# A copy of x threaded through a graph-network kernel: fewer chunks in the edge stage, loads two ahead instead of three

## The chip, the cores and the metric

The kernel runs on one core of one Trainium2 chip. The metric is the device time of one execution in microseconds (us); the median of three runs of the kernel before is 634.72 us (633.71 to 638.59).

## The reference, cut to what matters

`x` has 10000 rows of 512 float32 numbers; there are 2500 edges, each with a source row `src` and a destination row `dst`. Two layers follow each other, and each adds its result to `x`:

```
h = relu(layernorm(x))
x = x + L0(h, src, dst, ...)     # messages of edges, summed per src row
h = relu(layernorm(x))
x = x + L1(h, [src, dst], ...)   # attention over edges, softmax per dst row; ends with "... @ Wo.T + bo"
return x
```

Only rows that are some edge's `src` or `dst` get more than a constant. Every other row of the output is `x` plus the bias `bo` of the second layer. So the kernel does two things: it works on 2500 edges (padded to 2560, 20 tiles of 128), and it copies all of `x`, with `bo` added, to the output. Rows that the layers touch are written over the copy later.

## The kernel before, in words

The edge work runs in four stages, one after another, each written as a loop of steps with the five instruction queues (TensorE, VectorE, ScalarE, GpSimd, SyncE) in lock-step by semaphores:

1. **The sorts.** The edges are ranked by `src` and by `dst`. VectorE ends them with the ranks (L1156).
2. **The edge stage** (`step_a`, steps 0 to 24 of each queue). For each tile of 128 edges, GpSimd gathers the rows of `x` (L493), VectorE and ScalarE normalise them, TensorE multiplies, VectorE makes the message tile `Pt` (L1248), and GpSimd scatters `Pt` to a sorted place in DRAM, `psort` (L498). A step starts on VectorE with the statistics of a gathered tile (L1227). The GpSimd queue of step t issues the gather of tile t + 4, then the scatter of tile t - 5, then two or three small scatters of the sorted keys: `skey` in steps 0 to 7, `drec` in steps 8 to 15.
   `Pt` has two buffers: VectorE may write one again (and ScalarE its first 128 columns, L714) only when the scatter of two tiles before has landed.
3. **The sums** (`step_b`). Sorted tiles come back, are summed per row on TensorE, and go through the first layer's end and the second layer's first matmuls. GpSimd gathers the old rows of `x`, fills and reads a lookup table.
4. **The attention** (`step_c`).

The copy of `x` is threaded through the first three. `x` is seen as 128 partitions of 40000 numbers, cut into 40 chunks of 1024 columns (512 KB each; the last one is 64 columns wide). For a chunk, SyncE issues a load (`base_load`, L409), an engine adds the bias (`add_bias`, L357), and SyncE issues a store (`base_store`, L414):

- Chunks 0 to 11 (`FIRST` = 12) are added by GpSimd beside the sorts, before its first work of the edge stage.
- Chunks 12 to 27 (`IN_A` = 16) are added by VectorE in steps 1 to 16 of the edge stage, behind the four instructions that make `M` (L1263 to L1266) and ahead of the next step's statistics.
- Chunks 28 to 39 (`REST` = 12) are added by GpSimd in steps 2 to 13 of the sums.

Through the first 28 chunks four buffers are in use (`BR` = 4): two called `base` and two that lie in `hs_o`. In the sums only the two `base` buffers are. SyncE takes its queue in order: `base_load(c + LEAD)` with `LEAD` = 3 waits until the store of the chunk that had that buffer before, c - 1, has landed; only then does SyncE come to `base_store(c)`. The same queue carries, in the edge stage, the loads of three weight matrices (1 MB each, steps 2, 4 and 6) and the loads of the sorted keys (L404, steps 11 and 17).

ScalarE waits ahead of the sums for the stores of the last four chunks of the edge stage, since `hs_o` is used there; GpSimd waits ahead of the attention for the stores of the last two chunks.

Of the kernel before, what the change touches and what calls it, by code (L numbers as in the profile page):

```python
# [31 lines left out]
NCH = -(-FLAT // CH)  # L32
FIRST = 12
IN_A = 16
AHEAD = 4
# [6 lines left out]
REST = NCH - FIRST - IN_A  # L42
BR = 4
LEAD = 3
EPS = 1e-5
# [24 lines left out]
def chunk_buffer(c):  # L70

    return c % BR if c < FIRST + IN_A else c % 2


# [39 lines left out]
def gnn_kernel(nc, x, src_cols, edge_cols, f_t, rcut_cols, r_cols,  # L114
# [25 lines left out]
    with ctx:  # L140
# [95 lines left out]
        qs, ks = qk[:, 0, :], qk[:, 1, :]  # L236
# [138 lines left out]
        def _(sp_):  # L375
# [46 lines left out]
            def step_a(tau, b):  # L422
                if 2 <= tau < IN_A + 2 - LEAD:
                    base_load(FIRST + LEAD + tau - 2)
                if 2 <= tau < IN_A + 2:
                    base_store(FIRST + tau - 2, v_base, tau - 1)
                if isinstance(tau, int) and tau in (2, 4, 6):
# [17 lines left out]
            def step_b(tau, b):  # L445
                q = 1 - b
                if real(tau):
                    wait(eng, bp_st, tau - 1)
                    eng.dma_start(Pt[b][:, :], psort[bass.ds(G * tau, P), :]).then_inc(b_P[b], 16)
                if 0 <= tau - 1 < REST:  # L450
                    base_load(FIRST + IN_A + tau - 1)
                if 0 <= tau - 2 < REST:
                    base_store(FIRST + IN_A + tau - 2, g_base, FIRST + tau - 1)
                if tau == 6:
# [25 lines left out]
        def _(eng):  # L480
# [81 lines left out]
            def step_b(tau, b):  # L562
                if real(tau + AHEAD):
                    wait(eng, bv_x1, tau - 1)
                    rows_to_slot(tau + AHEAD)
                if 0 <= tau - 2 < REST:
                    add_bias(eng, FIRST + IN_A + tau - 2, g_base)
                for t in spread(tau, NT // 2):
                    scatter(table, srow_i[:, t:t + 1], slot_i[:, t:t + 1], N, g_table)
                if tau == NT // 2:  # L570
                    eng.wait_ge(g_table, 16 * NT)
                for t in spread(tau - NT // 2, NT // 2):
                    gather(td[:, t:t + 1], table, dx_i[:, t:t + 1], N, g_look)
                    gather(ts[:, t:t + 1], table, ds_i[:, t:t + 1], N, g_look)
# [491 lines left out]
        def _(eng):  # L1066
# [156 lines left out]
            def step_a(tau, b):  # L1223
# [33 lines left out]
                if real(tau - 2):  # L1257
# [9 lines left out]
                        w[3].unsqueeze(1).broadcast_to([P, 3, C]), ALU.mult, ALU.mult).then_inc(av_M, 1)  # L1267
                if 1 <= tau <= IN_A:
                    add_bias(eng, FIRST + tau - 1, v_base)
                if tau == 2:  # L1270
# [247 lines left out]
```

## Time and profile before

| what | value |
|---|---|
| median of three runs | 634.72 us (633.71 to 638.59) |
| the profiled execution, its own time | 637.27 us |
| its span, first to last instruction | 635.5 us |
| TensorE, VectorE, ScalarE, GpSimd busy | 77%, 72%, 37%, 56% of the span |
| mean granted TensorE clock | 0.905 of full speed |
| hardware queue (SyncE's DMAs): bytes, share of 16 engines | 68.60 MB, 35.2% |
| software queue (GpSimd's indirect DMAs): bytes, share | 41.63 MB, 21.7% |

In the trace VectorE is DVE, GpSimd is POOL, ScalarE is ACT, TensorE is PE and SyncE's queue is SP or SPq. L357 is line 357 of the kernel. Busy shares are means over four stages with different limits, so the text below reads each stage by itself. In the trace the ranks of the sorts are made at about 72 us, the edge stage runs from there to about 224 us, the sums to about 420 us, the attention to the end.

### The profile page before, as it was taken

To read this page: it belongs to the slowest core of one execution; us is meant where nothing else is said; L and a number is where in the kernel's file an instruction comes from. 1 tells how busy PE (TensorE), PEld (TensorE's weight loads), DVE (VectorE), ACT (ScalarE), POOL (GpSimd) and SP (SyncE) were. 2 spreads that over 40 slices of the span, in tenths; PEclk is the share of its full clock that TensorE was granted. 3 is DMA by queue.
4 is the path that set the end of the run, shared out by engine and by line. 5 is a ranking of instruction groups with operands and counts; after the bars stand their busy time and mean duration, and the time that the engine had idled before them with its cause. 6 is when DMAs were issued, how large, how long until landed. Compare 5 with 4: busy or idle time off the path is not lost.

```text
span 635.5 us, 8120 instructions
## 1 busy us (share of the span) xinstructions
PE 486.9 (77%) x2265; PEld 276.9 (44%) x2265; DVE 455.6 (72%) x1239; ACT 234.6 (37%) x500; POOL 353.8 (56%) x320
## 2 busy tenths in 40 slices
PE   6779485546388756887888998636799999999971
PEld 2656254435266643443444444312345444454430
DVE  8647877647568936676776666736899999999850
ACT  0635443445235733333334434212343333433210
POOL 2654677756443255654787677038667656564210
PEclk9989778777689958999999999876899999999997
DMA  5866778987776155899966437235345433442000
GB/s 127 288 180 188 232 232 329 289 195 157 189 210 240 51 171 209 250 259 297 293 228 215 151 125 273 89 115 158 128 160 161 128 119 109 132 135 90 28 30 10
DMA packets 43946, 110.75 MB, mean 174 GB/s; under 512 B 10808, under 2 KB 11764, under 8 KB 43370
## 3 DMA queue, kind: packets, MB, share of 16 engines
q1 hardware_dynamic: 26622, 68.60, 35.2%
q0 software_dynamic: 17280, 41.63, 21.7%
q8 instruction: 19, 0.31, 0.2%
q14 instruction: 25, 0.20, 0.1%
HBM read 63.81 MB, written 52.02 MB: 182 GB/s over the span
## 4 chain that ended last, share of the span: by engine, by line
PE 41%; DMA 16%; DVE 15%; issue 7%; ACT 5%; POOL 2%; SPq 0%; POOLq 0%; DVEq 0%; ACTq 0%
PE bank L967 16%; PE bank L1044 11%; DMA out_dram<-base 6%; DMA out_dram<-hs_o 5%; PE bank L1059 3%; PE bank L986 3%; ACT hs_o L753 2%; DMA Pt<-psort_scratch 2%; PE bank L978 2%; DVE st L1357 2%; DVE xg L1364 2%; POOL skey_scratch L498 2%; ACT hs_o L771 2%; DVE near L1305 2%; DMA psort_scratch<-Pt,rank_s 1%
## 5 line engine op out<-in xcount | busy, mean ns | idle before, releaser
L967 PE MATMUL bank<-WT,hT 128*128 128x512 f16 x480 | 111.2, 382 | 9.0 <-issue 7.5
L1044 PE MATMUL bank<-WA,hs_o 128*128 128x512 f32 x160 | 74.0, 605 | 2.9 <-ACT hs_o L771 1.2
L967 PEld LDWEIGHTS bank<-WT,hT 128*128 128x128 f16 x480 | 46.1, 99 | 60.8 <-issue 12.1
L967 PE MATMUL bank<-WT,M 128*128 128x512 f16 x240 | 60.5, 406 | 7.0 <-DVE M L1450 6.7
L357 POOL TENSOR_TENSOR base<-base,bo_rot 128x1024 f32<-128x1024 f32 (+1 forms) x18 | 40.4, 2243 | 13.5 <-DMA base<-x_dram 13.2
L498 POOL DMA_INDIRECT psort_scratch<-Pt,rank_s x20 | 21.1, 1054 | 46.1 <-DVE Pt L1248 44.3
L1044 PEld LDWEIGHTS bank<-WA,hs_o 128*128 128x128 f32 x160 | 28.8, 190 | 33.4 <-issue 28.7
L493 POOL DMA_INDIRECT XO<-x_dram,sx_i x20 | 20.6, 1032 | 37.9 <-DVE XO L1343 29.4
L967 PEld LDWEIGHTS bank<-WT,M 128*128 128x128 f16 x240 | 24.8, 109 | 35.2 <-issue 14.5
L498 POOL DMA_INDIRECT out_dram<-WA,drow_i x20 | 20.1, 1005 | 31.6 <-DVE WA L1457 27.1
L935 PE MATMUL bank<-WA,M 128*128 128x128 f32 x120 | 22.7, 339 | 17.7 <-DVE Pt L1248 17.5
L493 POOL DMA_INDIRECT WT<-x1c_scratch,td x20 | 21.4, 1070 | 19.4 <-DMA x1c_scratch<-XO 13.6
L978 PE MATMUL bank<-ident,hs_o 128*128 128x128 f32 x80 | 13.5, 293 | 22.6 <-ACT hs_o L753 22.6
L606 POOL TENSOR_TENSOR WT<-WT,bo_sb 128x512 f32<-128x512 f32 x20 | 25.5, 1275 | 6.5 <-DVE WA L1457 6.0
L935 PEld LDWEIGHTS bank<-WA,M 128*128 128x128 f32 x120 | 19.4, 241 | 21.2 <-issue 21.2
L1331 DVE SCALAR_TENSOR_TENSOR hT<-bank,hT 128x512 f16<-128x512 f32 x20 | 13.8, 690 | 20.4 <-ACT hT L730 20.4
L753 ACT ACTIVATE hs_o<-XO,nb,rstd 128x512 f32<-128x512 f32 x20 | 16.3, 813 | 30.5 <-DVE nb L1317 30.5
L748 ACT ACTIVATE std<-mv,eps 128x1 f32<-128x1 f32 x20 | 5.9, 295 | 56.0 <-DVE mv L1359 56.0
L1248 DVE SCALAR_TENSOR_TENSOR Pt<-bank,ur,Dr 128x128 f32<-128x128 f32 x60 | 18.0, 381 | 11.8 <-DMA psort_scratch<-Pt,rank_s 10.3
L493 POOL DMA_INDIRECT base<-kv_scratch,ts x10 | 10.0, 1004 | 27.4 <-DVE vw_f L1446 16.1
L498 POOL DMA_INDIRECT skey_scratch<-key_f,rank_s x20 | 21.7, 1086 | 6.1 <-issue 5.8
L917 PE MATMUL bank<-hT,WA 128*128 128x512 f32 x40 | 24.9, 710 | 0.0
(264 smaller groups left out, 1318.7 us busy)
## 6 DMA issues: line engine op xcount, KB each, us to landing
base<-x_dram SPq DMA_DIRECT2D x25, 512.0 KB, 5.3
out_dram<-base SPq DMA_DIRECT2D x25, 512.0 KB, 4.8
hs_o<-x_dram SPq DMA_DIRECT2D x14, 512.0 KB, 5.1
out_dram<-hs_o SPq DMA_DIRECT2D x14, 512.0 KB, 5.9
Pt<-psort_scratch SPq DMA_DIRECT2D x20, 256.0 KB, 3.5
x1c_scratch<-XO SPq DMA_DIRECT2D x20, 256.0 KB
kv_scratch<-xg SPq DMA_DIRECT2D x20, 256.0 KB, 3.2
kv_scratch<-vw_f SPq DMA_DIRECT2D x20, 256.0 KB, 3.3
```

What stands on the lines that cost most here:

```text
L357: eng.tensor_tensor(v, v, bo_rot[:, 0:w].unsqueeze(1).broadcast_to([P, k, w]), ALU.add)\
L493: eng.indirect_dma_start(out=dst, out_offset=None, in_=src, in_offset=bass.IndirectOffsetOnAxis(ap=idx, axis=0), bounds_check=rows - 1, oo ...
L498: eng.indirect_dma_start(out=dst, out_offset=bass.IndirectOffsetOnAxis(ap=idx, axis=0), in_=src, in_offset=None, bounds_check=rows - 1, oo ...
L606: eng.tensor_tensor(xb[t % XR], xd[t % XR], bo_sb[:, :], ALU.add).then_inc(cg_y, 1)
L753: eng.activation(hs[q], XO[:, t, :], ACT.Relu, bias=nb[q][:, 1:2], scale=rstd[q][:, 1:2]).then_inc(bs_hs, 1)
L917: eng.matmul(banks[2][:, :], w_v_sb[:, :], hT[b][:, C:5 * C], start=True, stop=True)\
L935: eng.matmul(banks[4][:, i * C:(i + 1) * C], M[q][:, 3 + i, :], wvb[:, :], start=True, stop=True)
L967: last = eng.matmul(bank[:, :], h_parts[:, a, k * C:(k + 1) * C], w_parts[w][:, c, k, :], start=(k == 0 and i == 0), stop=(k == 3 and i == 2))
L978: last = eng.transpose(banks[4][:, k * C:(k + 1) * C], hs[b][:, k * C:(k + 1) * C], ident[:, :])
L986: eng.matmul(banks[q][:, :], mask[q][:, :], Pt[q][:, :], start=True, stop=True).then_inc(bp_cum, 1)
L1044: last = eng.matmul(banks[7][:, :], oT[q][:, k * C:(k + 1) * C], wo_sb[:, k, :], start=(k == 0), stop=(k == 3))
L1059: eng.matmul(banks[4][:, :], mask[b][:, :], vw[b][:, 0:D], start=True, stop=True)
```

## The change

`FIRST` becomes 17, `IN_A` 10, and so `REST` becomes 13; `LEAD` becomes 2. In the edge stage VectorE adds a chunk at every second step (1, 3, ..., 19); SyncE issues its store, and the load of the chunk two further on, one step later. In the sums the 13 chunks stand in steps 2, 3, 4, 6, 7, 9, 10, 11, 13, 14, 16, 17 and 18, each loaded one step ahead.

```diff
-FIRST = 12
-IN_A = 16
+FIRST = 17
+IN_A = 10
...
-LEAD = 3
+LEAD = 2
...
+def chunk_of_step(first, apart, n, tau):
+
+    ks = [k for k in range(n) if first + int(apart * k) == tau]
+    return ks[0] if ks else None
+
+
+def chunk_of_a(tau):
+
+    return chunk_of_step(1, 2, IN_A, tau)
+
+
+def chunk_of_b(tau):
+
+    return chunk_of_step(2, 1.4, REST, tau)
...
             def step_a(tau, b):
-                if 2 <= tau < IN_A + 2 - LEAD:
-                    base_load(FIRST + LEAD + tau - 2)
-                if 2 <= tau < IN_A + 2:
-                    base_store(FIRST + tau - 2, v_base, tau - 1)
+                k = chunk_of_a(tau - 1)
+                if k is not None:
+                    if k + LEAD < IN_A:
+                        base_load(FIRST + LEAD + k)
+                    base_store(FIRST + k, v_base, k + 1)
...
-                if 0 <= tau - 1 < REST:
-                    base_load(FIRST + IN_A + tau - 1)
-                if 0 <= tau - 2 < REST:
-                    base_store(FIRST + IN_A + tau - 2, g_base, FIRST + tau - 1)
+                k = chunk_of_b(tau + 1)
+                if k is not None:
+                    base_load(FIRST + IN_A + k)
+                k = chunk_of_b(tau)
+                if k is not None:
+                    base_store(FIRST + IN_A + k, g_base, FIRST + k + 1)
...
-                if 0 <= tau - 2 < REST:
-                    add_bias(eng, FIRST + IN_A + tau - 2, g_base)
+                k = chunk_of_b(tau)
+                if k is not None:
+                    add_bias(eng, FIRST + IN_A + k, g_base)
...
-                if 1 <= tau <= IN_A:
-                    add_bias(eng, FIRST + tau - 1, v_base)
+                k = chunk_of_a(tau)
+                if k is not None:
+                    add_bias(eng, FIRST + k, v_base)
```

## Rows read from the trace of the kernel before

**Rows 1.** Chain of waits, edge stage: start us, us, what it waited in
```profile
116.26 5.72 DMA out_dram<-base
...
181.82 6.46 DMA out_dram<-hs_o
188.30 5.20 DMA hs_o<-x_dram
```

**Rows 2.** SyncE's waits, 72 to 200 us: in total, times, longest us
```profile
SPq L409 <- DMA out_dram<-hs_o: 51.4, 8, 10.6
SPq L409 <- DMA out_dram<-base: 49.8, 7, 13.5
```

**Rows 3.** Timeline of VectorE, edge stage: start us, us, instruction [idle before <-releaser]
```profile
130.31 0.91 DVE L1248 SCALAR_TENSOR_TENSOR Pt<-bank,ur,Dr 128x128 f32<-128x128 f32 x3 [5.50 <-DMA psort_scratch<-Pt,rank_s]
...
187.06 1.23 DVE L357 TENSOR_TENSOR hs_o<-hs_o,bo_rot 128x1024 f32<-128x1024 f32 x1 [1.11 <-DMA hs_o<-x_dram]
...
190.06 0.89 DVE L1248 SCALAR_TENSOR_TENSOR Pt<-bank,ur,Dr 128x128 f32<-128x128 f32 x3
...
195.41 0.68 DVE L1227 BATCH_NORM_STATS2 st<-XO 128x6 f32<-128x512 f32 x1
...
199.38 0.68 DVE L1227 BATCH_NORM_STATS2 st<-xg 128x6 f32<-128x512 f32 x1
...
223.37 0.90 DVE L1248 SCALAR_TENSOR_TENSOR Pt<-bank,ur,Dr 128x128 f32<-128x128 f32 x3 [1.03 <-ACT Dr L711]
```

**Rows 4.** Timeline of GpSimd, edge stage
```profile
71.97 1.02 POOL L493 DMA_INDIRECT XO<-x_dram,xidx  x1
...
129.38 1.05 POOL L493 DMA_INDIRECT XO<-x_dram,xidx  x1 [0.30 <-issue]
...
175.11 0.99 POOL L498 DMA_INDIRECT psort_scratch<-Pt,rank_s  x1 [4.12 <-DVE Pt L1248]
```

**Rows 5.** GpSimd's waits, 130 to 181 us: in total, times, longest us
```profile
POOL psort_scratch L498 <- DVE Pt L1248: 16.1, 5, 4.3
```

**Rows 6.** DMA issues: count, median us from issue to landing
```profile
psort_scratch<-Pt,rank_s POOLq DMA_INDIRECT x20, 5.6
```

**Rows 7.** Timeline of GpSimd beside the sorts
```profile
32.99 2.34 POOL L357 TENSOR_TENSOR base<-base,bo_rot 128x1024 f32<-128x1024 f32 x1
...
42.62 2.34 POOL L357 TENSOR_TENSOR hs_o<-hs_o,bo_rot 128x1024 f32<-128x1024 f32 x1 [3.08 <-DMA hs_o<-x_dram]
...
69.48 2.34 POOL L357 TENSOR_TENSOR hs_o<-hs_o,bo_rot 128x1024 f32<-128x1024 f32 x1 [2.93 <-DMA hs_o<-x_dram]
```

**Rows 8.** Timeline of SyncE beside the sorts: load, store, next load
```profile
38.44 0.33 SPq L409 DMA_DIRECT2D hs_o<-x_dram  x1
38.81 0.43 SPq L414 DMA_DIRECT2D out_dram<-hs_o  x1
43.80 0.33 SPq L409 DMA_DIRECT2D hs_o<-x_dram  x1
```

**Rows 9.** Windows: us, five engines' busy us, clock, DMA share, GB/s
```profile
16.00:20.00 4.00, 1.78 (x16) 1.33 (x14) 3.21 (x4) 2.04 (x2) 0.00 (x0) 1.00 1.02 364
...
49.00:60.00 11.00, 11.00 (x82) 6.80 (x81) 8.23 (x14) 5.70 (x10) 4.97 (x3) 1.00 0.65 191
```

**Rows 10.** Timeline of VectorE, end of the sorts
```profile
70.22 1.63 DVE L1156 TENSOR_SCALAR rank_s<-src_count 128x20 int32<-128x20 f32 x1
71.77 0.16 DVE L1156 TENSOR_SCALAR rank_d<-dst_count 128x20 int32<-128x20 f32 x1
```

**Rows 11.** Timeline of VectorE, sums: one instruction in three steps
```profile
329.94 0.74 DVE L1364 SCALAR_TENSOR_TENSOR xg<-bank,descale,bk_sb 128x512 f32<-128x512 f32 x1
...
338.71 0.74 DVE L1364 SCALAR_TENSOR_TENSOR xg<-bank,descale,bk_sb 128x512 f32<-128x512 f32 x1
...
346.84 0.74 DVE L1364 SCALAR_TENSOR_TENSOR xg<-bank,descale,bk_sb 128x512 f32<-128x512 f32 x1
```

**Rows 12.** Timeline of GpSimd, start of the attention
```profile
409.34 1.15 POOL L493 DMA_INDIRECT WT<-x1c_scratch,td  x1 [13.64 <-DMA x1c_scratch<-XO]
```

## The prediction

> **What bounds the kernel now.** I read first the chain of waits, the list that follows the last instruction back to what released it. From 116 to 193 us it is hardly an engine at all: it goes from one store of a chunk to the next [rows 1]. Eight links "DMA out_dram<-..." stand there (the first and the last are shown), then a load. The reader should see that the copy of x, which nobody needs before the end, sets the pace of the edge stage.
>
> Then SyncE's own waits: in that stage its loads (L409) waited 51.4 + 49.8 = 101.2 us for stores to land [rows 2]. With LEAD 3 and four buffers the load of chunk c + 3 waits for the store of c - 1, which SyncE issued one place earlier. So every chunk costs a whole landing, nothing overlaps, and the load reaches VectorE late, which holds the next step's statistics.
>
> Third, the timeline of VectorE. A step with no chunk takes 199.38 - 195.41 = 3.97 us [rows 3]; the chain from 116.26 to 188.30 needs 9.0 us for each of its eight links [rows 1]. In front of an add of a chunk VectorE stood idle for the load, 1.11 us in the one shown [rows 3]. Fourth, GpSimd, which decides what is left when the copy is gone. From 71.97 to 129.38 us it issues 44 indirect DMAs back to back, 57.41 / 44 = 1.305 us each, with no wait but its own issue [rows 4]. After that it waits 16.1 us in five places for VectorE's `Pt` [rows 5]. So the first nine steps are bound by GpSimd's list and steps 9 to 16 by the copy. Only the second part can be won, and all that GpSimd starts later is lost in full.
>
> **Part 1, the adds beside the sorts: 17 for 12.** They stand in GpSimd's queue ahead of that list. Before, the last add starts at 69.48 and ends at 71.82 [rows 7], just as the ranks, for which GpSimd waits as well, are made (71.77 + 0.16 = 71.93, [rows 10]). What do five more cost? With the old pace the answer is 5 times the store's round trip: a store issued at 38.81 lets the load go at 43.80, 4.99 us, plus 0.37 between the two issues, 5.36 [rows 8]; the last add would end at 71.8 + 26.8 = 98.6. With LEAD 2 the load waits for a store issued two places earlier, so two stores and two loads are in flight. The pace then has three lower ends:
> - GpSimd alone: 2.34 + 0.2 = 2.5 us.
> - One buffer's round: load 42.62 - 38.44 = 4.2, add 2.34, store 5.0, issues 0.8, in all 12.3 us for four buffers, 3.1 us a chunk [rows 7, 8].
> - The DMA engines: at a share of 0.65 they move 191 GB/s, so some 294 GB/s at a full share; a chunk moves 1.05 MB in and out, 3.6 us. The loads at the start reached 364 GB/s, 2.9 us [rows 9].
>
> I take 3.3, between the round and the scaled share. The add of chunk 4 starts at 32.99 [rows 7], and this stays, since its load waits for the first store in both kernels. Twelve more starts at 3.3 and one add: 33.0 + 39.6 + 2.3 = 74.9 us. So GpSimd's list starts d = 3 us later; the ends are d = 0 (the ranks hold it at 71.9 anyway) and d = 26.8.
>
> The adds also meet VectorE. While an add runs, a VectorE instruction can stretch: the first rank took 1.63 us beside the add that ended at 71.82, the second, right after it, 0.16 [rows 7, 10]. Denser adds will hit more of these at the end of the sorts. I cost it at nothing, because they end with the adds, and GpSimd waits for both; if that cover fails it is one add, 2.3 us. The Trainium skill (SBUF — State Buffer, section SBUF: two separate sides) says that GpSimd and VectorE share a port pair as an exclusive lock, and whichever holds it blocks the other for the whole instruction; by that rule, with which these two rows agree, the ranks could come one add later than I count, which is that same 2.3 us.
>
> **Part 2, the edge stage: 10 chunks for 16.** SyncE's load now follows a store that was issued two chunks, four steps, earlier. At some 6 us a step that is over 20 us for a wait that was 13.5 at its longest [rows 2], so neither the load nor VectorE's add should wait. VectorE's adds themselves (10 for 16, 1.2 us each, [rows 3]) hide: steps of 4.0 and 5.2 us alternate, under GpSimd's 4 or 5 instructions, 5.2 to 6.5 us. The loads of the sorted keys stand behind chunk stores in SyncE's queue; those come sooner as well.
>
> What binds then is GpSimd. Its scatter of step 15 stood at 175.11 [rows 4]. Take out the 16.1 us of waits that lie before it and add d: 175.1 - 16.1 + 3.0 = 162.0. That scatter must land before VectorE's `Pt` of step 16: 1.0 + 5.6 us [rows 6] and 0.3 for the rest, 168.9. Before, this `Pt` began at 190.06 [rows 3]. So the gain, if GpSimd never waits, is 24.1 - d = 21.1 us.
>
> It will wait somewhat. `Pt` has two buffers, so a scatter, its landing and the next `Pt` (1.0 + 5.6 + 0.9 = 7.5 us) must fit in two GpSimd steps, 11.8 us. They do, by 4 us, but a landing can be late: VectorE waited 5.50 us for one at 130 us [rows 3], beside the weights and the chunks. The weights still come, and now earlier in the steps, since SyncE is no longer behind. I put this at w = 3 us, between 0 and the 16.1 of before.
>
> The rest of the stage (190.06 to 223.37, [rows 3]) I move as a block. It loses one late chunk in step 16 and gets two adds of 1.2 us in steps 17 and 19, which cancels. Late next there is the load of the `dst` keys, which needs GpSimd's last key scatter in step 15; I cost it at nothing, since SyncE reaches it without the stores of four chunks, and if it is late that is part of w.
>
> **Part 3, the sums.** A step with a full add takes 338.71 - 329.94 = 8.77 us, the next one, whose add is 64 columns, 346.84 - 338.71 = 8.13 [rows 11]. So a full chunk costs 0.64 us. Before there are 11 full ones here, after there are 12: +0.6. The last adds move from step 13 to step 18, into steps in which GpSimd has four lookups (5.2 us) and now an add (2.5 us): 7.7 against a step of 8.1, which fits. Three more steps with lookups carry an add, so GpSimd ends the stage some 7 us later; it waits 13.64 us at the start of the attention [rows 12], which covers that. If it didn't, the attention would start up to 1 us late for each us beyond. SyncE's stores wait for these adds with `kv` stores queued behind; those have two buffers, cost nothing.
>
> **The sum.** -24.1 + 3.0 + 3.0 + 0.6 = -17.5 us. The profiled execution took 637.27, so it would be 619.8; it stood 2.6 us over the median of the runs. Against that median, 634.72 - 17.5 = 617.2 us.
>
> **Rivals.**
> 1. *The copy gets to the DMA's full rate.* Then the adds end with the ranks, d = 0, and with less left over w = 1: -24.1 + 1 + 0.6 = -22.5, 612.2 us. For it: the 364 GB/s. Against: a single load took 4.2 us. The Trainium skill (DMA: Bandwidth & Descriptors, Anatomy of one DMA) fits, on the GpSimd path, 2.0 us plus bytes over 436 GB/s, an estimate of 3.2 us for half a megabyte, by which GpSimd's 2.5 us would be the pace; the trace, with 4.2 and 5.0 us on the other path, does not agree. Chance 0.17.
> 2. *The wait moves to the scatters.* If landings like the one behind the 5.50 us become usual, each of the steps 9 to 16 loses a little over 1 us, w = 11: -24.1 + 3 + 11 + 0.6 = -9.5, 625.2 us. For it: the wait of 5.50 us. Against: half the chunk traffic leaves exactly these steps. Chance 0.20.
> 3. *Slower: the adds keep their old pace* (another wait on SyncE, or landings that grow as more DMAs are in flight). The place is GpSimd's queue ahead of the first gather, and from there every us counts in full. At 5.36 us, d = 26.8: -24.1 + 26.8 + 3 + 0.6 = +6.3, 641 us. It turns from gain to loss where d = 20.5, the last add ending at 92.3, a pace of (92.3 - 2.3 - 33.0) / 12 = 4.75 us. Against it: the rule that made the 5.36 is gone, and the DMA engines are at 0.65. Chance 0.06.
>
> **How the numbers follow.** The forecast, 617.2 us, has 0.57; its own range, pace 3.1 (d = 0.7) with w = 2 to pace 3.6 (d = 6.7) with w = 5, is 614 to 623. With rivals 1 and 2 the range is 610 to 628; outside lie rival 3 and the far ends of w. About 1%, 6.3 us, is what runs of this kernel can tell from no change (their spread is 4.9 us). Faster by more than that: forecast, rival 1 and most of rival 2, 0.87. Within: the rest of rival 2 and half of rival 3, 0.10. Slower: 0.03.
>
> **What would show it.** Part 1: the last GpSimd add beside the sorts ends near 75 us. Part 2: in the chain the links "DMA out_dram<-..." of the edge stage are gone and GpSimd's instructions stand there; SyncE's 101 us of waits for stores shrink to those beside the sorts; VectorE has no idle time in front of L357; GpSimd's waits for `Pt` are some 3 us before its step 15; the last `Pt` of the stage is near 206. Part 3: 12 steps of 8.8, the rest 8.1, and a wait of about 7 us where 13.64 stood. The prediction is wrong if the adds end past 85 us, or if VectorE or ScalarE wait for scatters in most steps.

## The result and the profile after

The changed kernel took 618.39 us in the median of four runs (617.29 to 619.63), the kernel before 636.65 us (633.71 to 639.50) on the same chip at the same time: a ratio of 0.9714, with a 95% interval of 0.9657 to 0.9771. The profiled execution took 617.91 us, its span is 616.0 us, 19.5 less than before. Chips differ in what the same kernel takes on them (before: 644.58 on one, 638.28 on another), so below ratios within one chip are compared, and places in a trace. The profiled execution of e10 below took 619.33 us at a granted clock of 0.903, where the kernel's other three took 610.0 to 613.9 at 0.916 to 0.923, so its trace is read only up to step 16 of the edge stage.

In the traces after, the lines have moved: `add_bias` is L373, loads and stores of chunks are L425 and L430, gathers and scatters L512 and L517, the statistics L1247, `Pt` L1268 (ScalarE's part L734), the ranks L1176, the marked instruction of the sums L1385.

The chain of waits of the changed kernel in the edge stage (start us, us, what it waited in):

```profile
99.22 1.18 POOL XO L512
...
100.71 6.62 DMA psort_scratch<-Pt,rank_s
...
119.31 7.99 DMA psort_scratch<-Pt,rank_s
...
155.48 9.57 DMA psort_scratch<-Pt,rank_s
```

Where links "DMA out_dram<-..." stood [rows 1] there is none. GpSimd's gathers and scatters stand there, and between them landings of scatters of `Pt`, of up to 9.57 us.

The waits of the changed kernel from 72 to 200 us, by engine (in total, times, longest us):

```profile
SPq L430 <- DVE base L373: 59.5, 5, 16.0
SPq L430 <- DVE hs_o L373: 43.4, 5, 11.0
SPq L425 <- DMA out_dram<-hs_o: 1.6, 1, 1.6
...
POOL psort_scratch L517 <- DVE Pt L1268: 17.9, 6, 3.3
...
DVE Pt L1268 <- DMA psort_scratch<-Pt,rank_s: 19.0, 5, 7.5
...
ACT Pt L734 <- DMA psort_scratch<-Pt,rank_s: 28.7, 7, 9.4
```

The same waits of VectorE and ScalarE in the kernel before:

```profile
DVE Pt L1248 <- DMA psort_scratch<-Pt,rank_s: 10.3, 3, 5.5
...
ACT Pt L714 <- DMA psort_scratch<-Pt,rank_s: 20.0, 4, 7.5
```

SyncE's 101.2 us behind stores [rows 2] are 1.6 us. It still waits for as long, but now its stores wait for VectorE's adds: SyncE is early instead of late, and no add of the stage waits for it any more. What has grown stands in the last two lines: VectorE and ScalarE each wait 8.7 us more than before for scatters of `Pt` to land. Whether that costs time is asked below (e3, e4).

The timeline of GpSimd in the changed kernel, first beside the sorts, then at the end of its list and at the start of the attention (start us, us, instruction, idle before it and its releaser):

```profile
32.44 4.63 POOL L373 TENSOR_TENSOR base<-base,bo_rot 128x1024 f32<-128x1024 f32 x2
...
70.42 2.34 POOL L373 TENSOR_TENSOR base<-base,bo_rot 128x1024 f32<-128x1024 f32 x1 [1.58 <-DMA base<-x_dram]
72.91 1.02 POOL L512 DMA_INDIRECT XO<-x_dram,xidx  x1
...
78.19 1.92 POOL L517 DMA_INDIRECT skey_scratch<-key_f,rank_s  x1 [0.30 <-issue]
...
155.48 1.03 POOL L517 DMA_INDIRECT psort_scratch<-Pt,rank_s  x1 [0.31 <-issue]
...
160.73 0.99 POOL L517 DMA_INDIRECT psort_scratch<-Pt,rank_s  x1 [0.31 <-issue]
...
389.77 1.16 POOL L512 DMA_INDIRECT WT<-x1c_scratch,td  x1 [10.55 <-DMA x1c_scratch<-XO]
```

Twelve adds lie between the starts at 32.44 and 70.42: (70.42 - 32.44) / 12 = 3.17 us a chunk, where it was a full round trip of a store before [rows 7, 8]. GpSimd's list starts at 72.91 for 71.97, and its scatter of step 15 stands at 160.73 for 175.11 [rows 4]; up to there no wait is longer than 0.4 us, and the 17.9 us of waits for `Pt` all lie behind it. One of its scatters, at 78.19, takes 1.92 us where most take 1.0; the next fence has what stood beside it.

The timeline of VectorE in the changed kernel:

```profile
71.12 1.68 DVE L1176 TENSOR_SCALAR rank_s<-src_count 128x20 int32<-128x20 f32 x1
72.71 0.16 DVE L1176 TENSOR_SCALAR rank_d<-dst_count 128x20 int32<-128x20 f32 x1
...
78.02 1.22 DVE L373 TENSOR_TENSOR base<-base,bo_rot 128x1024 f32<-128x1024 f32 x1
...
165.13 0.90 DVE L1268 SCALAR_TENSOR_TENSOR Pt<-bank,ur,Dr 128x128 f32<-128x128 f32 x3 [3.08 <-DMA psort_scratch<-Pt,rank_s]
167.49 1.22 DVE L373 TENSOR_TENSOR base<-base,bo_rot 128x1024 f32<-128x1024 f32 x1
...
170.48 0.89 DVE L1268 SCALAR_TENSOR_TENSOR Pt<-bank,ur,Dr 128x128 f32<-128x128 f32 x3
...
204.52 0.90 DVE L1268 SCALAR_TENSOR_TENSOR Pt<-bank,ur,Dr 128x128 f32<-128x128 f32 x3 [1.22 <-ACT Dr L731]
...
230.93 0.72 DVE L1385 SCALAR_TENSOR_TENSOR xg<-bank,descale,bk_sb 128x512 f32<-128x512 f32 x1
...
395.83 0.75 DVE L1385 SCALAR_TENSOR_TENSOR xg<-bank,descale,bk_sb 128x512 f32<-128x512 f32 x1 [2.89 <-PE bank L987]
```

No add of a chunk has idle time in front of it any more (two are shown, at 78.02 and 167.49). `Pt` of step 16 is at 170.48 for 190.06, the last one at 204.52 for 223.37 [rows 3]. From there the two kernels hardly differ. To the first gather of the attention it is 389.77 - 204.52 = 185.25 us, before 409.34 - 223.37 = 185.97; from that gather to the end of the span 226.2 us in both. So the gain of 19.5 us in the span was made before 170.5 us (19.6), the rest of the edge stage gave back 0.7, the sums returned 0.7.

The DMA's load in a window of the changed kernel (us, five engines' busy us, clock, DMA share, GB/s):

```profile
49.00:60.00 11.00, 11.00 (x82) 6.80 (x81) 8.27 (x13) 5.60 (x9) 8.53 (x4) 1.00 0.97 360
```

From 49 to 60 us the DMA engines were busy for 0.65 and moved 191 GB/s [rows 9]; now it is 0.97 and 360 GB/s. The rate grew by 1.88, the share by 1.49. In five other traces with the same adds beside the sorts (e3, e5, e10 to e12) this window has 306 to 327 GB/s at 0.91 to 0.94.

### The profile page after: what moved, and what is told of

Read it like the earlier page. It is cut to its first block, busy times and chain, and to the rows that moved or that the text cites. A ratio compares the mean times of both kernels' runs of the same rounds, so it can differ in the third digit from the quotient of the medians.

```text
span 616.0 us, 8120 instructions
## 1 busy us (share of the span) xinstructions
PE 482.6 (78%) x2265; PEld 272.3 (44%) x2265; DVE 449.2 (73%) x1233; ACT 234.2 (38%) x500; POOL 367.9 (60%) x326
## 4 chain that ended last, share of the span: by engine, by line
PE 43%; DVE 16%; issue 10%; DMA 6%; ACT 6%; POOL 4%; POOLq 0%; DVEq 0%; SPq 0%
PE bank L987 16%; PE bank L1064 11%; DMA psort_scratch<-Pt,rank_s 4%; PE bank L1079 3%; PE bank L1006 3%; ACT hs_o L773 3%; DVE st L1378 2%; PE bank L998 2%; DVE xg L1385 2%; ACT hs_o L791 2%; POOL skey_scratch L517 2%; DVE near L1326 1%; PE bank L1045 1%; DVE near L1329 1%; PE bank L955 1%
## 5 line engine op out<-in xcount | busy, mean ns | idle before, releaser
L987 PE MATMUL bank<-WT,hT 128*128 128x512 f16 x480 | 112.8, 386 | 8.2 <-issue 6.8
L373 POOL TENSOR_TENSOR base<-base,bo_rot 128x1024 f32<-128x1024 f32 (+1 forms) x22 | 50.1, 2281 | 10.5 <-DMA base<-x_dram 10.1
L1064 PEld LDWEIGHTS bank<-WA,hs_o 128*128 128x128 f32 x160 | 28.7, 189 | 33.5 <-issue 28.7
L512 POOL DMA_INDIRECT XO<-x_dram,sx_i x20 | 21.3, 1067 | 35.7 <-DVE XO L1364 29.5
L955 PE MATMUL bank<-WA,M 128*128 128x128 f32 x120 | 20.7, 317 | 27.0 <-DVE Pt L1268 27.0
L517 POOL DMA_INDIRECT out_dram<-WA,drow_i x20 | 20.1, 1006 | 31.6 <-DVE WA L1478 27.1
L517 POOL DMA_INDIRECT psort_scratch<-Pt,rank_s x20 | 21.2, 1059 | 28.7 <-DVE Pt L1268 25.0
L1268 DVE SCALAR_TENSOR_TENSOR Pt<-bank,ur,Dr 128x128 f32<-128x128 f32 x60 | 18.0, 382 | 20.9 <-DMA psort_scratch<-Pt,rank_s 19.0
L512 POOL DMA_INDIRECT WT<-x1c_scratch,td x20 | 21.4, 1072 | 16.3 <-DMA x1c_scratch<-XO 10.5
L955 PEld LDWEIGHTS bank<-WA,M 128*128 128x128 f32 x120 | 17.7, 221 | 30.1 <-issue 30.1
L512 POOL DMA_INDIRECT base<-kv_scratch,ts x10 | 10.1, 1005 | 27.6 <-DVE vw_f L1467 16.1
L517 POOL DMA_INDIRECT skey_scratch<-key_f,rank_s x20 | 21.4, 1068 | 6.1 <-issue 5.2
L517 POOL DMA_INDIRECT out_dram<-XO,srow_i x20 | 21.1, 1054 | 6.0 <-issue 6.0
```

Of the source, the lines that this page charges most:

```text
L373: eng.tensor_tensor(v, v, bo_rot[:, 0:w].unsqueeze(1).broadcast_to([P, k, w]), ALU.add)\
L512: eng.indirect_dma_start(out=dst, out_offset=None, in_=src, in_offset=bass.IndirectOffsetOnAxis(ap=idx, axis=0), bounds_check=rows - 1, oo ...
L517: eng.indirect_dma_start(out=dst, out_offset=bass.IndirectOffsetOnAxis(ap=idx, axis=0), in_=src, in_offset=None, bounds_check=rows - 1, oo ...
L955: eng.matmul(banks[4][:, i * C:(i + 1) * C], M[q][:, 3 + i, :], wvb[:, :], start=True, stop=True)
L987: last = eng.matmul(bank[:, :], h_parts[:, a, k * C:(k + 1) * C], w_parts[w][:, c, k, :], start=(k == 0 and i == 0), stop=(k == 3 and i == 2))
L1064: last = eng.matmul(banks[7][:, :], oT[q][:, k * C:(k + 1) * C], wo_sb[:, k, :], start=(k == 0), stop=(k == 3))
```

## The experiments

The theory was the prediction's: the wait for stores is taken out by the loads being two ahead, GpSimd's list of indirect DMAs then binds the edge stage, every microsecond by which that list starts later or lasts longer is lost in full, and some 3 us go to late landings. The rivals: the gain is that of fewer chunks in the edge stage, not of the loads; or the copy's traffic still delays what matters. By the record, runs e1 to e4 and, later, e10 to e12 were on one chip (before there 644.58 us, median of 19 runs, and 644.19, median of 7), so that e12, the changed kernel, is the measure for all of these; e5 to e8 were on another (before 638.28, median of 7), with e5 as their measure.

Across chips one stretch is compared: from GpSimd's first gather of the edge stage to VectorE's `Pt` of step 16. In the changed kernel it is 170.48 - 72.91 = 97.6 us; by the forecast, with w = 0, it is 168.9 - 3.0 - 72.0 = 93.9. With 12 adds (e1) the first two gathers of that list, of tiles 2 and 3, are issued ahead of the ranks; they take 2.6 us, which is added to e1's stretch where it is compared.

**e1: the loads alone.** The kernel before with one number changed.

```diff
-LEAD = 3
+LEAD = 2
```

> The kernel before with LEAD 2 in place of 3 and nothing else: 12 chunks beside the sorts, 16 in the edge stage, one at every step. Theory (the order of load and store on SyncE held the edge stage, the number of chunks in it did not): the adds beside the sorts end near 57 us, GpSimd starts at 72 us with the ranks, the last Pt of the stage comes near 206 us and the time is 617 to 623 us. Rival (the traffic of a chunk in every step is what held it): landings of scatters grow past 10 us, VectorE and ScalarE wait for them in most steps, the last Pt stays after 214 us and the time is 627 to 634 us.

Measured: 621.39 us, ratio 0.9652 (0.9586 to 0.9719). Its GpSimd beside the sorts, and its waits from 72 to 200 us:

```profile
55.88 2.35 POOL L357 TENSOR_TENSOR hs_o<-hs_o,bo_rot 128x1024 f32<-128x1024 f32 x1 [1.01 <-DMA hs_o<-x_dram]
58.38 1.02 POOL L493 DMA_INDIRECT XO<-x_dram,xidx  x1
...
72.88 1.00 POOL L493 DMA_INDIRECT XO<-x_dram,xidx  x1 [12.18 <-DVE rank_s L1156]
74.18 1.01 POOL L498 DMA_INDIRECT skey_scratch<-key_f,rank_s  x1 [0.30 <-issue]
```

```profile
SPq L409 <- DMA out_dram<-hs_o: 8.4, 2, 5.4
SPq L409 <- DMA out_dram<-base: 6.4, 3, 3.6
...
DVE Pt L1248 <- DMA psort_scratch<-Pt,rank_s: 16.6, 7, 6.5
```

With all 16 chunks left in the edge stage, SyncE's waits for stores fall from 101.2 to 14.8 us, and the whole gain is there: the changed kernel on this chip (e12) has 620.80 us, 0.9642. The stretch is longer, though. From the third gather it is 175.18 - 72.88 = 102.3 us, with the 2.6 of the first two 104.9. The rival's sign, landings past 10 us, is there as well (up to 14.4 us from a scatter to the `Pt` that waits for it), but not the time that went with it. The last add ends at 58.2, two gathers follow, and the ranks release GpSimd at 72.88: 12 us in which it does nothing, and into which the change puts five more adds, ahead of those two gathers.

**e2: the split alone.** The changed kernel with its loads three ahead again.

```diff
-LEAD = 2
+LEAD = 3
```

> The changed kernel with LEAD 3: 17 chunks beside the sorts, 10 in the edge stage at every second step, but each load waits for the store one place ahead. Theory (GpSimd's list starts when the adds end, and from there every us counts): the adds keep 5.4 us a chunk and end near 99.6 us, 26.8 us later than with LEAD 2, and the time is 640 to 645 us, slower than the kernel before. Rival (GpSimd's list has slack, the edge stage is held by other waits): at most half of the 26.8 us comes through, under 632 us.

Measured: 645.13 us, ratio 1.0020 (0.9981 to 1.0058). The end of its adds, and a line of SyncE's waits from 72 to 200 us:

```profile
91.00 2.34 POOL L373 TENSOR_TENSOR hs_o<-hs_o,bo_rot 128x1024 f32<-128x1024 f32 x1 [2.98 <-DMA hs_o<-x_dram]
96.44 2.34 POOL L373 TENSOR_TENSOR base<-base,bo_rot 128x1024 f32<-128x1024 f32 x1 [3.10 <-DMA base<-x_dram]
```

```profile
SPq L425 <- DMA out_dram<-base: 42.1, 7, 11.7
```

The adds keep the old pace, 96.44 - 91.00 = 5.44 us, and end at 98.8; this is the prediction's rival 3 built. Fewer chunks in the edge stage give nothing where those added beside the sorts come late. Against e12 on the same chip e2 is 24.3 us slower, and its list starts 98.92 - 75.29 = 23.6 us later: about all of it comes through, as the theory had it. Against the kernel before it was expected to be slower, and the runs show no difference: by the interval between 1.2 us faster and 3.7 slower, where the rival had 6.3 slower. In the traces its last `Pt`, at 233.45, is 10.1 us behind that of the kernel before, but that trace is from runs in which the kernel before took 636.65 us and not 644.58, so why no loss is left stays open.

**e3: no copy in the edge stage.** Chunks 17 to 26 are left out, with their loads, adds and stores.

```diff
 def chunk_of_a(tau):
-    return chunk_of_step(1, 2, IN_A, tau)
+    return None
...
```

> The changed kernel without the ten chunks of the edge stage: chunks 17 to 26 are neither loaded, added nor stored. Theory (GpSimd's list is the bound, the copy costs only a few late landings and two adds behind it): 3 to 6 us less than the changed kernel, 612 to 616 us, with the last Pt near 200 us. Rival (the traffic of the copy still holds the stage): 10 us less or more, under 609 us.

Measured: 612.96 us, ratio 0.9516 (0.9449 to 0.9584). Its chain in the edge stage, VectorE's waits from 72 to 200 us, and the window from GpSimd's first gather to its scatter of step 15 (us, busy us of PE, PEld, DVE, ACT and POOL, clock, DMA share, GB/s):

```profile
132.25 9.07 DMA psort_scratch<-Pt,rank_s
...
155.76 9.37 DMA psort_scratch<-Pt,rank_s
```

```profile
DVE Pt L1269 <- DMA psort_scratch<-Pt,rank_s: 19.1, 7, 6.3
```

```profile
75.86:161.02 85.16, 55.17 (x267) 39.93 (x268) 54.49 (x194) 42.15 (x88) 65.33 (x65) 0.79 0.55 127
```

The same window of the changed kernel:

```profile
72.90:160.72 87.82, 55.03 (x281) 40.76 (x282) 63.81 (x208) 42.81 (x89) 67.97 (x65) 0.81 0.74 218
```

With no chunk moving the landings still take 9 to 10 us, and VectorE waits 19.1 us for them as it did with ten chunks: so most of that is not the copy's work. Yet the stretch falls to 169.43 - 75.87 = 93.6 us, 4 less, and the time to 8.4 us under e1 and 7.8 under the changed kernel (e12) on the same chip. That is more than the theory's 3 to 6 us and less than the rival's 10. The last window shows where: for the same 65 instructions GpSimd is busy 67.97 us in the changed kernel and 65.33 here. Something in the copy makes GpSimd's own instructions longer. e10 and e11 ask what.

**e4: a longer list for GpSimd.** Three small writes of zeros to a row that is zero anyway, in each of its steps 0 to 15.

```diff
+for k in range(3 if tau < 16 else 0):
+    wait(eng, g_pad, 3 * tau + k)
+    eng.memset(zero_row[:, :], 0.0).then_inc(g_pad, 1)
```

> The changed kernel with three small memsets more on GpSimd in each of the steps 0 to 15 of the edge stage, ahead of the key scatters; by the 0.51 us of the same memset at the start of the trace about 1.5 to 1.7 us a step, 24 to 27 us in all on GpSimd. Theory (GpSimd's list is the bound up to step 15): nearly all of it comes through, less some 3 us of slack, 637 to 643 us. Rival (VectorE's and ScalarE's waits for landings are the bound, GpSimd has slack): under 628 us.

Measured: 643.01 us, ratio 0.9995 (0.9963 to 1.0026). One of the paddings in GpSimd's timeline, and the waits from 72 to 200 us:

```profile
156.66 1.66 POOL L570 MEMSET zero_row<- 1x512 f32 x3
```

```profile
DVE Pt L1272 <- DMA psort_scratch<-Pt,rank_s: 38.9, 8, 11.9
...
ACT Pt L738 <- DMA psort_scratch<-Pt,rank_s: 50.8, 9, 13.8
```

Sixteen paddings of some 1.6 us net add 25 us to the list. In the trace the last `Pt` moves by 229.13 - 204.52 = 24.6; in the runs the time is 22 us above e12's on the same chip. The whole gain of the change is gone. GpSimd's waits for `Pt` vanish, those of the other two engines for what GpSimd issues about double. So the list binds the stage as far as it was lengthened, up to step 15, and a VectorE that waits for a landing is mostly a VectorE that is ahead of GpSimd.

**e5: the changed kernel once more,** on the chip of the next three, as their measure.

> The changed kernel as it is, on the chip of the runs beside it, so that they can be compared with it. By its ratio to the kernel before (0.971) it comes 2.9% under the kernel before. If the split into 17, 10 and 13 adds to what LEAD 2 gives, its ratio lies under the 0.965 that LEAD 2 alone reached; if the split gives nothing, the two ratios are within 0.5% of each other.

Measured: 617.63 us, ratio 0.9687 (0.9614 to 0.9759). Its interval holds most of e1's: beyond the loads two ahead, the new split gives nothing that these runs can tell (nor does e12 beside e1, on one chip). The stretch is 173.22 - 73.57 = 99.7 us.

**e6: gathers ahead of the last adds.** In GpSimd's queue the gathers of tiles 2 to 5, which need no ranks, go between the adds of chunks 8 to 11, and out of the head of the list.

```diff
-            eng.wait_ge(v_hid, EP // D + 2)
-            for t in range(2, AHEAD):
-                gather(rows_in[t], x, xidx[:, t:t + 1], N, x_in[t])
...
+                if c == 7:
+                    eng.wait_ge(v_hid, EP // D + 2)
+                if 8 <= c < 12:
+                    t = c - 6
+                    gather(rows_in[t], x, xidx[:, t:t + 1], N, x_in[t])
...
-                if real(tau + AHEAD):
+                if real(tau + AHEAD) and tau >= 2:
```

> The changed kernel with GpSimd's gathers of tiles 2 to 5 put between its adds beside the sorts (after the adds of chunks 8 to 11), ahead of where they stood. Theory (GpSimd's list after the adds is the bound, 1.3 us an entry): the list is 4 entries, 5.2 us, shorter; the adds end 1 to 3 us later, since part of the gathers falls into waits for loads; 2 to 4 us less than the changed kernel. Rival (late landings are the bound now): within 1 us of it.

Measured: 615.26 us, ratio 0.9649 (0.9580 to 0.9717), 2.4 us under e5 (616.87 to 620.20; here 614.55 to 616.22). The last add ends at 76.2, the last `Pt` is at 201.94 (e5: 206.35). Four gathers, 5.2 us, leave the list, and the adds end some 3 us later for it.

**e7: the same with one add less.** e6 with 16 chunks beside the sorts and 14 in the sums.

```diff
-FIRST = 17
+FIRST = 16
...
-    return chunk_of_step(2, 1.4, REST, tau)
+    return chunk_of_step(2, 1.3, REST, tau)
```

> As the run with the early gathers, with 16 chunks beside the sorts and 14 in the sums (steps 2 to 18, 1.3 apart). Theory: the adds end with the ranks, so GpSimd's list starts 1 to 3 us sooner than with 17, and one add more in the sums costs 0.6 us: 3 to 5.5 us less than the changed kernel, the fastest of these. Rival (late landings are the bound): within 1 us of the changed kernel.

Measured: 610.39 us, ratio 0.9556 (0.9485 to 0.9627), 7.2 us under e5, which is more than was expected. GpSimd's timeline at the start of its list:

```profile
73.29 1.02 POOL L517 DMA_INDIRECT skey_scratch<-key_f,rank_s  x1 [0.15 <-issue]
```

The list starts with its first scatter at 73.29, when e5 still has four gathers ahead. The last `Pt` is at 200.42, 5.9 us before e5's. The trace gains 8.0 us in all; why some 2 us of it come behind the edge stage stays open. This is the fastest version that does the whole computation, 4.4% under the kernel before.

**e8: loads two ahead and early gathers, old split.** The edit of e6 made to e1.

> The kernel before with LEAD 2 (12, 16 and 12 chunks, one at every step) and the four gathers early. GpSimd's list starts with the ranks and is 5.2 us shorter. Theory (the list binds): 4 to 5.2 us less than LEAD 2 alone, a ratio to the kernel before near 0.958. Rival (with a chunk in every step the landings bind): no change from LEAD 2 alone, 0.965.

Measured: 613.83 us, ratio 0.9598 (0.9513 to 0.9683). What holds GpSimd:

```profile
74.04 1.01 POOL L498 DMA_INDIRECT skey_scratch<-key_f,rank_s  x1 [14.52 <-DVE rank_s L1158]
```

With 12 adds and the gathers done early, GpSimd waits 14.5 us for the ranks. Two of the four gathers stood ahead of the ranks in e1 already, so the edit takes two entries, 2.6 us, out of the list and not the 5.2 us of the expectation. By these traces, adds put into that gap are free until the ranks; those beyond push the list.

**e9: the adds of the sums in every step.** The changed kernel with its 13 chunks in steps 2 to 14.

```diff
-    return chunk_of_step(2, 1.4, REST, tau)
+    return chunk_of_step(2, 1, REST, tau)
```

> The changed kernel with its 13 chunks of the sums in steps 2 to 14, one at every step, as the kernel before had them; beside the sorts and in the edge stage nothing changes. The question is where the sums lost 0.7 us where 0.6 us more was forecast. Theory (in the step that follows the 1 MB load of wo, a chunk load right behind the Pt load makes the step long; in the changed kernel that step has none): the step of 8.8 us there becomes 10 us again, and the steps from the first to the last L1385 of the stage take 166.5 to 167.5 us instead of 164.9. Rival (the step's length has nothing to do with the chunk): no step near wo over 9.3 us, 164.5 to 165.5 us.

One run: 623.83 us beside 638.83 for the kernel before. From the first to the last of the marked instructions of the sums:

```profile
234.83 0.72 DVE L1385 SCALAR_TENSOR_TENSOR xg<-bank,descale,bk_sb 128x512 f32<-128x512 f32 x1
...
401.97 0.75 DVE L1385 SCALAR_TENSOR_TENSOR xg<-bank,descale,bk_sb 128x512 f32<-128x512 f32 x1 [2.89 <-PE bank L987]
```

That is 167.14 us; spread out it is 395.83 - 230.93 = 164.90 us, and 165.9 in e5. So spreading the same 13 chunks is worth 1.2 to 2.2 us, by a single run. That the excess would lie in one step of 10 us behind the load of a weight matrix did not come: it is smeared over several steps of 9.1 to 10.0 us.

**e10: the transfers without the adds.** In the changed kernel VectorE's ten adds of the edge stage cover 64 columns instead of 1024; the bias of the other columns is left out.

```diff
-            width, r = chunk_width(c), chunk_buffer(c)
+            width, r = (64 if FIRST <= c < FIRST + IN_A else chunk_width(c)), chunk_buffer(c)
```

> The changed kernel, but VectorE's ten adds of the edge stage cover 64 columns instead of 1024 (the bias of the other columns of those chunks is left out); all loads and stores stay. Measure: the stretch from GpSimd's first gather to Pt of step 16 on VectorE, 97.6 us in the changed kernel and 99.7 in its second run, 93.6 without the copy in this stage; and GpSimd's busy time from that gather to its scatter of step 15, 68.0 and 68.8 us against 65.3. Theory: the adds themselves cost, since they hold up GpSimd's instructions and VectorE's next step; then this run stands near the one without the copy, 93.5 to 95 us and 65.3 to 66 us busy, and is 4 to 6 us faster than the changed kernel on the same chip. Rival: the transfers cost, since they delay landings; then 97 us or more, 68 us busy, and no more than 1.5 us faster.

**e11: the adds without the transfers.** The changed kernel without the loads and stores of chunks 17 to 26; VectorE adds in the two `base` buffers, once their last stores have landed, and those chunks of the output are not written.

```diff
 def chunk_of_a(tau):
-    return chunk_of_step(1, 2, IN_A, tau)
+    return None
...
-                k = chunk_of_a(tau)
+                k = chunk_of_step(1, 2, IN_A, tau)
                 if k is not None:
-                    add_bias(eng, FIRST + k, v_base)
+                    last = FIRST - 1 if k % 2 == (FIRST - 1) % 2 else FIRST - 4
+                    wait(eng, base_out[chunk_buffer(last)], 16 * chunk_use(last))
+                    ...
+                    eng.tensor_tensor(v, v, ..., ALU.add).then_inc(v_base, 1)
```

> The changed kernel, but the loads and stores of chunks 17 to 26 are left out, while VectorE still makes its ten adds of 1024 columns at the same steps, on the two base buffers. Theory that the adds cost: from GpSimd's first gather to Pt of step 16 it takes 96.5 to 99.5 us, GpSimd is busy for about 68 us up to its scatter of step 15, and the time is within 1.5 us of the changed kernel on the same chip. Rival that the transfers cost: 93.5 to 95 us, about 65.5 us busy, and 4 to 6 us faster than the changed kernel.

**e12: the changed kernel a third time,** beside them.

> The changed kernel itself, as the measure for the two runs beside it: a ratio to the kernel before of about 0.970, 97.5 to 100 us from GpSimd's first gather to Pt of step 16, GpSimd busy for 68 to 69 us in that list up to its scatter of step 15.

Measured: e10 613.83 us, ratio 0.9507 (0.9450 to 0.9565); e11 620.46 us, 0.9643 (0.9588 to 0.9699); e12 620.80 us, 0.9642 (0.9591 to 0.9692). The windows from the first gather to the scatter of step 15, of e10:

```profile
75.53:160.48 84.95, 56.14 (x279) 42.31 (x279) 56.81 (x208) 42.81 (x89) 65.13 (x65) 0.77 0.76 220
```

of e11, with one of its adds and what GpSimd issued beside it:

```profile
75.05:163.72 88.67, 55.63 (x277) 40.86 (x278) 62.98 (x207) 42.83 (x89) 67.87 (x65) 0.83 0.50 122
```

```profile
80.17 1.22 DVE L1296 TENSOR_TENSOR base<-base,bo_rot 128x1024 f32<-128x1024 f32 x1
...
80.34 1.92 POOL L520 DMA_INDIRECT skey_scratch<-key_f,rank_s  x1 [0.30 <-issue]
```

and of e12, with two rows of its GpSimd:

```profile
75.28:166.56 91.28, 55.99 (x266) 41.29 (x267) 59.41 (x191) 41.04 (x86) 67.42 (x65) 0.76 0.76 206
```

```profile
79.77 1.01 POOL L517 DMA_INDIRECT skey_scratch<-key_f,rank_s  x1 [0.30 <-issue]
...
135.17 0.99 POOL L517 DMA_INDIRECT psort_scratch<-Pt,rank_s  x1 [2.38 <-DVE Pt L1268]
```

In the table, in us, the list is the time from GpSimd's first gather to its scatter of step 15; busy and waits are GpSimd's within it.

| | chunks moved | full adds | list | busy | waits for `Pt` | stretch to `Pt` of step 16 |
|---|---|---|---|---|---|---|
| e3 | 0 | 0 | 85.2 | 65.3 | 0 | 93.6 |
| e10 | 10 | 0 | 85.0 | 65.1 | 0 | 169.43 - 75.54 = 93.9 |
| e11 | 0 | 10 | 88.7 | 67.9 | 1.3 | 171.52 - 75.06 = 96.5 |
| changed | 10 | 10 | 87.8 | 68.0 | 0 | 97.6 |
| e5 | 10 | 10 | 90.2 | 68.8 | 2.2 | 99.7 |
| e12 | 10 | 10 | 91.3 | 67.4 | 4.7 | 175.24 - 75.29 = 100.0 |

The adds cost, the transfers alone do not. Without the adds (e10) the time falls by 0.0135 of 644.19, 8.7 us, somewhat more than the 4 to 6 that were expected, to where it is with no copy in the stage (e3: 0.9516), and GpSimd is as quick as there, while the DMA engines carry 220 GB/s. Without the transfers (e11) the time stays (0.9643 for 0.9642). Whether transfers add something beside the adds is not settled: e11's stretch is 1.1 to 3.5 us under those of the changed kernel's three traces.

The list is 2.7 to 6.3 us longer with the adds and transfers than without the adds, and 2.1 to 3.7 of that is GpSimd's busy time. In e3 and e10 none of its 65 entries takes over 1.2 us. In the changed kernel four do, gathers and scatters alike (at 78.19, 88.38, 115.01 and 141.52); each overlaps an add of VectorE and ends 0.8 to 0.9 us after the add does. The rest is waits for a late `Pt`, and these are not all the adds': the 2.38 us in e12 follow a `Pt` that VectorE could begin only 12.1 us after the scatter it waited for. Behind the stretch lie two more adds, in steps 17 and 19; from `Pt` of step 16 to the last one it is 31.6 us in e3 and 33.2 in e12.

## Why the prediction came out

It gave 617.2 us, a gain of 17.5. The time was 618.39, a gain of 18.3 against the runs beside it. That the two lie within 1 us is in part luck: beside their own runs of the kernel before e5 and e12, the same kernel, gained 20.7 us and 23.4, and in the profiled execution errors of the terms cancel:

| term, us | forecast | trace |
|---|---|---|
| waits taken out of the edge stage, to `Pt` of step 16 | -24.1 | -24.1 |
| d, GpSimd's list starts later | +3.0 | +0.9 |
| w, what is lost further up to that `Pt` | +3.0 | +3.6 |
| rest of the edge stage as a block | 0 | +0.7 |
| sums | +0.6 | -0.7 |
| sum | -17.5 | -19.6 |

The first row is taken over into the second column, and w is what remains of the 190.06 - 170.48 = 19.6 us. The last sum is 0.1 above the spans' 19.5: the roundings and the attention.

**What binds** was right, and was shown. Taking the wait out by the loads alone (e1) gives the gain, a longer list takes it back, in the trace nearly one for one (e4), and the old loads with the new split gain nothing (e2).

**d was 0.9 for 3.0 here, and about right elsewhere.** The term rests on the pace of 3.3 us, put between the round of one buffer, 3.1, and the scaled share, 3.6. In the profiled execution it is 3.17; in the seven other traces with the same 17 adds and no gathers between them (e3 to e5, e9 to e12) it is 3.24 to 3.36, and the list starts 1.6 to 3.9 us behind the 71.97 of the kernel before (not all on the chip of that trace). So the pace was well chosen, and 0.9 is the low end. What was wrong is the scaled share as a bound: a busy share of 0.65 at 191 GB/s did not mean 294 GB/s at most, since the DMA engines then moved 360 GB/s at 0.97, and 306 or more in the other traces.

That the stretched rank instructions end with the adds held: the first took 1.68 us and ended at 72.80, the add beside it at 72.76. In e1, with no add beside it, the same instruction took 0.17 us. The Trainium skill (SBUF — State Buffer, section SBUF: two separate sides) has a VectorE instruction that uses the port pair it shares with GpSimd (one in a two-port mode, or one with two inputs in SBUF against a GpSimd instruction that reads SBUF) and a GpSimd instruction exclude each other on it for a whole instruction. The traces agree, 1.68 us against 0.17. Here the ranks end with the last add, at 72.87 us, for which GpSimd waits anyway, so that this cost nothing of its own.

**w was 3.6 here and 5.8 to 6.1 in e5, e9 and e12, and its cause was only half seen.** The step that failed is the one that costed VectorE's adds at nothing, as hidden under GpSimd's 4 or 5 instructions. They do not hide: with ten of them the list is 2.7 to 6.3 us longer than without (e10 and e3 against the changed kernel, e5 and e12), the stretch 4 to 6, and with sixteen chunks the stretch is 11 (e1's 104.9 against 93.9), while the chunks' transfers alone are worth nothing (e10 beside e3). The rule of the Trainium skill quoted above works in this direction too, and the prediction used it in the other alone. The trace of the kernel before had it already, a scatter beside an add:

```profile
77.24 1.92 POOL L498 DMA_INDIRECT skey_scratch<-key_f,rank_s  x1 [0.30 <-issue]
```

```profile
77.07 1.22 DVE L357 TENSOR_TENSOR base<-base,bo_rot 128x1024 f32<-128x1024 f32 x1
```

The list of [rows 4] was read as 44 entries of 1.305 us; there are 42 from 71.97 to 129.38, 1.37 us each, and some are long in this way.

"GpSimd's waits for `Pt` are some 3 us before its step 15" came in two of three traces: none in the profiled execution, 2.2 us in e5 and 4.7 in e12. Where there are none VectorE waits, as in the 3.08 us before 165.13, for the scatter issued at 155.48. The late landings that the prediction put w down to are real, but most of them come without the copy: from the scatter of step 15 to `Pt` of step 16 it takes 9.8 us in the changed kernel and 8.4 in e3, for the 6.9 that were counted. So e3's 93.6 us meet the 93.9 of the forecast by two errors that cancel, a list 1.9 us shorter and a landing 1.5 us longer than was counted.

Landings of 9 to 10 us were there in e3 as well, against the 5.6 of [rows 6]; with chunks and adds `Pt` begins up to 12.1 us behind its scatter (e12), in e3 up to 10.0, so of the longest at most 2 us are the copy's. Why a scatter takes so long in single steps stays open: that the key scatters in the same queue are the cause is a guess, and no run leaves them out.

**Rivals.** 1 was near in its price of the DMA in the profiled execution (360 GB/s, d = 0.9), not in the other traces (306 to 327 GB/s, d of 1.6 to 3.9); its w = 1 came in none, since w hangs on the adds. 2 was right that waits move to scatters, and wrong in what that costs (w of 3.6 to 6.1, not 11): VectorE's rose from 10.3 to 19.0 us, ScalarE's from 20.0 to 28.7, yet VectorE's are 19.1 with no copy in the stage, so that is mostly waiting ahead of GpSimd. 3 is real at its place (e2: the adds end at 98.8), but came out at no difference to the kernel before; by the interval its turning point lies between 95 and 100 us and not at the 92.3 that were worked out.

**The sums** missed their sign, by 1.3 us. One full chunk more does cost a step of 8.8 instead of 8.1 us, but the spreading was left out: in steps that follow each other with an add, some took 9.0 to 10.2 us before, and in e9 the same 13 chunks without the spreading cost 1.2 to 2.2 us. The wait at the start of the attention is 10.55 us, not about 7: it shrank by 3.1 us and not by 7, and why stays open.

**The split** is where reasoning in terms of the whole change hid something: 17, 10 and 13 were costed together with the loads. e1's 0.9652 against 0.9714, 0.9687 and 0.9642 of the changed kernel shows no value for them by themselves that the runs could tell. The traces show why. Counted from the first key scatter, an entry that stands at the same place of the list in both, to `Pt` of step 16 it is 175.18 - 74.18 = 101.0 us in e1 and 175.24 - 79.77 = 95.5 in e12 on the same chip (93.6 in the changed kernel, 95.7 in e5): six adds fewer are worth 5 to 7 us. But that scatter is issued 5.6 us later in e12 than in e1, since the five more adds end behind the ranks there (75.14) and push two gathers out of the gap as well. Whether the split pays once the four gathers are moved ahead stays open (e7: 0.9556; the old split, e8: 0.9598; the intervals overlap).

## What to carry to other kernels

When a transfer waits for a store issued one place earlier on the same queue, move the wait to an older store before moving work about: one number gave the whole of this change's gain that could be measured. Where an engine's in-order list binds a stage, count what it issues and look for entries that don't need what the stage waits for; four gathers put ahead of that point gave another 2.4 us, and 7.2 with one add less. Work put on an idle stretch of one engine is not free if it makes the instructions of the engine that binds longer: compare that engine's busy time for the same instructions with and without it. It also pushes back whatever stands behind it in the queue, which here cost as much as the six adds fewer gave.

## What the runs showed of the hardware

- The DMA engines' busy share is no linear measure of their rate: 191 GB/s at 0.65 and 360 GB/s at 0.97 (306 to 327 at 0.91 to 0.94 in e3, e5 and e10 to e12), for loads and stores of the same 512 KB, when two of each could be in flight instead of one.
- A scatter of a tile of 128 rows (`Pt`, 512 floats each) took 5.6 us to land in the median of the kernel before, and 9 to 10 us in single steps even where no chunk was copied and the share was 0.55 (e3).
- A VectorE instruction of 128x20 took 1.68 us beside a GpSimd add of 128x1024 and 0.17 us without one (e1). The other way round, a gather or scatter of GpSimd took up to 1.92 us beside a VectorE add of 128x1024 (1.22 us) in the changed kernel, ended 0.8 to 0.9 us after the add, and took 1.0 to 1.2 us with no add beside it (e3, e10).
